# Two transformer layers in one launch: routing work shared between VectorE and GpSimd, and a rebuilt border between the layers

## What was changed

- In `route`, VectorE keeps the reductions, the scans, the comparisons and the reciprocal. The products, subtractions, the sum of exponentials, the count arithmetic, the places and the slot numbers go to a `route` of GpSimd. Two new semaphores pass work back and forth.
- The addition of 1e-6 to the norms moves from VectorE to ScalarE. The second batch of router logits (20 tiles) leaves step 0 and is split over the two halves of step 1, and VectorE takes it in step 2.
- At the border the tiles are taken in the order 7, 0, 1, 6, 2, 3, 4, 5. Mean, variance and roots are made in two halves, and the first three tiles of the second layer are normalised before the last two tiles are added.
- GpSimd multiplies the gated branches between the last scaled tiles, not after them. TensorE turns the products from round 6 on, not 5, and puts the gate logits after its tile loop.
- The spread of the filter over channels (`enter`, 8 operations) moves from ScalarE to GpSimd. The spread of the taps (`loc`, 4 operations) stays on ScalarE, but three of its four go between the tiles.

The core of the diff:

```diff
@@ -30,6 +30,9 @@
 NS = T // ST
 TURN_ORDER = [NS - 1] + list(range(NS - 1))
 PART_ORDER = [3, 0, 1, 2]
+X1_ORDER = [NS - 1, 0, 1, NS - 2] + list(range(2, NS - 2))
+FIRST = 3
+GATED_AT = 6
 LO, HI = 0, 1
 HALF = H * J * HD // 2
 ET = 2 * P
...
@@ -363,10 +388,15 @@
                 r = tiles(rstd)[:, :, :, 0]
                 link(v.reciprocal(r, r))

-            def second_var():
-
-                link(v.tensor_tensor(tmp1, rstd, rstd, ALU.mult))
-                v.tensor_tensor(var, var, tmp1, ALU.mult).then_inc(s("var_ready"), 1)
+            def second_var(tiles=all_tiles):
+
+                r, va, a1 = (tiles(x)[:, :, :, 0] for x in (rstd, var, tmp1))
+                link(v.tensor_tensor(a1, r, r, ALU.mult))
+                v.tensor_tensor(va, va, a1, ALU.mult).then_inc(s("var_ready"), 1)
+
+            def second_std(tiles):
+                r = tiles(rstd2)[:, :, :, 0]
+                v.reciprocal(r, r).then_inc(s("rstd2_ready"), 1)


             def early_stats(n):
...
@@ -439,70 +461,37 @@
                                 W["bbr_row"].unsqueeze(1).broadcast_to([P, t1 - t0, H + E0]),
                                 ALU.add).then_inc(s("logits_in"), 1)
...
-            passed = gates[:, 0:NT * E0].rearrange("p (j e) -> p j e", e=E0)
-            number = small[:, 7 * T:7 * T + NT]
-
             def route(t):

-                if t == 1:
-                    take_logits(1)
-                elif t == 2:
+                if t == 3:
                     dve.wait_ge(s("logits_in"), 2)
-                    link(v.tensor_reduce(top, lg, AX.X, ALU.max))
-                    v.tensor_tensor(m3[1], lg, over_e(top), ALU.subtract).then_inc(s("shifted"), 1)
-                    link(v.tensor_tensor(m3[0], lg, over_e(top), ALU.is_equal))
-                elif t == 3:
-                    link(v.tensor_tensor(m3[0], m3[0], desc, ALU.mult))
+                    link(v.tensor_reduce(top, router, AX.X, ALU.max))
+                    v.tensor_tensor(m3[0], router, over_e(top), ALU.is_equal).then_inc(s("route_dve"), 1)
+                elif t == 5:
+                    dve.wait_ge(s("std_ready"), 3)
+                    v.reciprocal(rstd2, rstd2).then_inc(s("rstd2_ready"), 1)
+                    dve.wait_ge(s("route_pool"), 1)
                     link(v.tensor_reduce(top, m3[0], AX.X, ALU.max))
                     v.tensor_tensor(by_expert(onehot).rearrange("p e t -> p t e"), m3[0], over_e(top),
                                     ALU.is_equal).then_inc(s("onehot_ready"), 1)
-                    dve.wait_ge(s("onehot_ready"), 1)
-                elif t == 5:
-                    dve.wait_ge(s("std_ready"), 3)
-                    v.reciprocal(rstd2, rstd2).then_inc(s("rstd2_ready"), 1)
-                elif t == 6:
-                    dve.wait_ge(s("exp_ready"), 1)
-                    link(v.tensor_reduce(top, m3[1], AX.X, ALU.add))
-                elif t == 7:
+                elif t == 8:
+                    dve.wait_ge(s("route_pool"), 2)
                     dve.wait_ge(s("rows_ready"), 1)
                     v.reciprocal(rows3[:, :, P + 1], top).then_inc(s("gate_set"), 1)
-                elif t == 8:
                     dve.wait_ge(s("ranked"), 1)
                     v.tensor_copy(ranks_sb, ps[6][:, 0:2 * T * E0]).then_inc(s("ranks_in"), 1)
                     dve.wait_ge(s("ranks_in"), 1)
                     dve.wait_ge(s("route_in"), 16)
                 elif t == 9:
-                    link(v.tensor_tensor_scan(upto, G["reset"], before_t, 0.0, ALU.mult, ALU.add))
-                    link(v.tensor_scalar(count, by_expert(upto)[:, :, T - 1], 0.5 * (ET - 1), 1.0 / ET, ALU.add, ALU.mult))
-                    link(v.tensor_scalar(count, count, 12582912.0, None, ALU.add))
-                    link(v.tensor_scalar(count, count, 12582912.0, None, ALU.subtract))
-                elif t == 10:
-                    link(v.tensor_tensor_scan(ends, G["reset"][:, 1:1 + E0], count, 0.0, ALU.mult, ALU.add))
-                    link(v.tensor_tensor(base, ends, count, ALU.subtract))
-                    link(v.tensor_scalar(base, base, float(ET), None, ALU.mult))
-                    link(v.tensor_tensor(place, upto, before_t, ALU.subtract))
+                    v.tensor_tensor_scan(upto, G["reset"], before_t, 0.0, ALU.mult, ALU.add).then_inc(s("route_dve"), 1)
                 elif t == 11:
-                    link(v.tensor_tensor(place, place, before_p, ALU.add))
-                    link(v.tensor_tensor(by_expert(place), by_expert(place),
-                                         base.unsqueeze(2).broadcast_to([P, E0, T]), ALU.add))
-                elif t == 12:
-                    link(v.tensor_tensor(place, place, onehot, ALU.mult))
-                    link(v.tensor_reduce(top, by_expert(place).rearrange("p e t -> p t e"), AX.X, ALU.add))
-                elif t == 13:
-                    v.tensor_copy(slot[:], top).then_inc(s("slots_ready"), 1)
+                    dve.wait_ge(s("route_pool"), 3)
+                    v.tensor_tensor_scan(ends, G["reset"][:, 1:1 + E0], count, 0.0, ALU.mult, ALU.add).then_inc(s("route_dve"), 1)
+                    dve.wait_ge(s("route_dve"), 3)
+                elif t == 14:
+                    dve.wait_ge(s("slots_ready"), 1)
                     link(v.tensor_tensor(passed, ends.unsqueeze(1).broadcast_to([P, NT, E0]),
                                          G["tiles"].unsqueeze(2).broadcast_to([P, NT, E0]), ALU.is_le))
-                elif t == 14:
                     link(v.tensor_reduce(number, passed, AX.X, ALU.add))
                     link(v.tensor_scalar(number, number, float(E0 - 1), None, ALU.min))
                     v.tensor_copy(expert[:], number).then_inc(s("experts_known"), 1)
@@ -518,7 +507,6 @@

             def norm_scales(g):
...
@@ -561,6 +549,8 @@
                 by_key(t, LO)
                 if t >= 1:
                     spread_miss(t - 1, HI)
+                if t == 2:
+                    take_logits(1)
                 predict(t, LO)
                 spread_miss(t, LO)
                 by_key(t, HI)
...
@@ -659,20 +649,31 @@
             for n in range(4, NS):
                 scale_o(n)

-            for i in range(NS):
+            for n, i in enumerate(X1_ORDER):
                 xi = tA[:, i * SC:(i + 1) * SC]
-                dve.wait_ge(s("wo0_done"), i + 1)
-                dve.wait_ge(s("x_biased"), i + 1)
-                v.tensor_tensor(xi, ps[4 + i % 4][:], xi, ALU.add).then_inc(s("x1_ready"), 1)
-                dve.wait_ge(s("x1_ready"), i + 1)
+                dve.wait_ge(s("wo0_done"), n + 1)
+                dve.wait_ge(s("x_biased"), n + 1)
+                v.tensor_tensor(xi, ps[(4 + n) % 8][:], xi, ALU.add).then_inc(s("x1_ready"), 1)
+                dve.wait_ge(s("x1_ready"), n + 1)
                 last = token_stats(i, tA)
-
-
+                if n == 3:
+                    link(last)
+                    mean_var(first_tiles)
+                elif n == 4:
+                    dve.wait_ge(s("std_ready"), 4)
+                    invert_std(first_tiles)
+                    second_var(first_tiles)
+                elif n == 5:
+                    dve.wait_ge(s("std_ready"), 5)
+                    second_std(first_tiles)
+                    for m in range(FIRST):
+                        normalise(TURN_ORDER[m], tA, tG).then_inc(s("xn_ready"), 1)
             link(last)
-            mean_var()
-            dve.wait_ge(s("std_ready"), 4)
-            invert_std()
-            second_var()
+            mean_var(middle_tiles)
+            dve.wait_ge(s("std_ready"), 6)
+            invert_std(middle_tiles)
+            second_var(middle_tiles)
+
...
@@ -712,14 +713,14 @@
                 conv_taps(2, m, v_acc, [ps[0], ps[1]])
                 conv_taps(1, m, x1_acc, [ps[2], ps[3]])

-            for n, i in enumerate(TURN_ORDER):
-                normalise(i, tA, tG).then_inc(s("xn_ready"), 1)
-                if n == 1:
-                    dve.wait_ge(s("std_ready"), 5)
-                    v.reciprocal(rstd2, rstd2).then_inc(s("rstd2_ready"), 1)
-                if n >= 3:
-                    gate_taps(n - 3)
-            for m in range(NS - 3, NS + 1):
+            for n in range(FIRST, NS):
+                normalise(TURN_ORDER[n], tA, tG).then_inc(s("xn_ready"), 1)
+                if n == FIRST:
+                    dve.wait_ge(s("std_ready"), 7)
+                    second_std(middle_tiles)
+                else:
+                    gate_taps(n - FIRST - 1)
+            for m in range(NS - FIRST - 1, NS + 1):
                 gate_taps(m)
...
@@ -886,7 +887,8 @@

             def norm_roots(g):
                 act.wait_ge(s("norms_summed"), g + 1)
-                a.activation(norms[:], norms[:], ACT.Sqrt).then_inc(s("norms_ready"), 1)
+                link(a.activation(norms[:], norms[:], ACT.Sqrt))
+                a.activation(norms[:], norms[:], ACT.Identity, bias=eps6).then_inc(s("norms_ready"), 1)
...
```

(209 more changed lines are left out.)

27 lines of the change are left out of this document (10 added, 17 removed).

## The computation

```python
def reference(...):                       # x: (4, 1024, 128), fp32 throughout
    x = L0_attn_x
    xn = _layernorm(x, axis=-1)
    x = x + _L0_attn_ref(xn, ...) + _L0_ffn_ref(xn, ...)
    xn = _layernorm(x, axis=-1)
    x = x + _L1_attn_ref(xn, ...) + _L1_ffn_ref(xn, ...)
    return x

def _L0_attn_ref(x, ...):                 # 16 heads of 8; short convolution over 4 positions
    q, k, v = (_short_conv(x @ W.T + b, w_conv, b_conv) for each of the three)
    beta = jax.nn.sigmoid(x @ Wbeta.T + bbeta)
    v = jax.nn.silu(v)
    k, v, q = k / (|k| + 1e-6), v / (|k| + 1e-6), q / (|q| + 1e-6)      # norms per head
    def step(S, inp):                     # the delta rule, over all positions
        pred = jnp.einsum('bhk,bhkv->bhv', k_t, S)
        S = S + b_t[..., None, None] * (k_t[..., None] * (v_t - pred)[..., None, :])
        o_t = jnp.einsum('bhk,bhkv->bhv', q_t, S)
        return (S, o_t)
    return _rmsnorm(o, norm_w) @ Wo.T + bo

def _L0_ffn_ref(x, ...):                  # 8 experts, the best one for each token
    router_probs = jax.nn.softmax(xt @ Wr + br, axis=-1)
    gates = jnp.max(router_probs, axis=-1, keepdims=True)
    onehot = jax.nn.one_hot(jnp.argmax(router_probs, axis=-1), E)
    xn = layer norm of xt with ln_g, ln_b
    y = relu(xn @ W1[idx] + b1[idx]) @ W2[idx] + b2[idx]
    return y * gates

def _L1_attn_ref(u, ...):                 # state-space filter h of 16 poles per channel
    z = rmsnorm(u, pre_norm_w) @ in_proj_w.T
    x2, x1, v = split(depthwise convolution of z over 3 positions + short_b)
    xv = x1 * v
    y = (causal convolution of xv with h + xv * D_skip) * x2
    y = y @ out_proj_w.T + u
    zm = rmsnorm(y, post_norm_w)
    return y + gelu(zm @ l1_w.T) * (zm @ l2_w.T) @ l3_w.T

def _L1_ffn_ref(...):                     # 8 low-rank experts on one shared FFN, best 2 per token
    ...
```

## Baseline

| what | before |
|---|---|
| median of 3 timed runs | 825.53 us (825.43 to 829.59) |
| profiled execution | 828.68 us, span 826.9 us |
| mean granted TensorE clock | 0.936 of full speed |
| busy: PE / PE loads / VectorE / ScalarE / GpSimd | 88% / 58% / 63% / 46% / 49% |
| in the loop, of 30 us from 90 us on: PE / VectorE / GpSimd busy | 27.17 / 29.45 / 20.85 us |
| in the loop, of 30 us from 270 us on: PE / VectorE / GpSimd busy | 22.87 / 29.05 / 26.57 us |
| at the border, of 20 us from 540 us on: PE / VectorE / GpSimd busy | 11.00 / 12.41 / 6.80 us, granted clock 0.83 |
| query products on GpSimd, L1740 | 128 of 1293 ns |
| scatter of token rows on GpSimd, L1727 | 32 of 987 ns |

### Profiler output for the unedited kernel

One profiled execution on the slowest core, in us unless ns is written; L12 is line 12 of the kernel. 1 busy time (PEld: TensorE's weight loads), 2 busy tenths in 40 slices (PEclk: granted clock), 3 DMA queues, 4 the chain that ended last, 5 costly groups with the idle time before them and its releaser, 6 DMA issues.

```text
span 826.9 us, 9595 instructions
## 1 busy us (share of the span) xinstructions
PE 730.9 (88%) x3328; PEld 476.8 (58%) x3328; DVE 522.5 (63%) x826; ACT 382.2 (46%) x663; POOL 404.8 (49%) x340
## 2 busy tenths in 40 slices
PE   3998898879998867789999996559899999998997
PEld 1654454445554534478889864326777556655665
DVE  7468998999999999819834357877577010002342
ACT  1443544244543622368764417645545565544321
POOL 1025597657988889955542235232016443455000
PEclk9998999999999989999999955688799999999999
DMA  8000002002200100685470041000000000000011
GB/s 327 1 0 1 0 2 101 1 1 75 99 17 17 63 13 20 161 200 167 138 228 5 1 158 27 0 1 1 1 1 1 0 1 1 0 1 1 25 39 39
DMA packets 25679, 40.00 MB, mean 48 GB/s; under 512 B 10840, under 2 KB 18904, under 8 KB 25184
## 3 DMA queue, kind: packets, MB, share of 16 engines
q1 hardware_dynamic: 23136, 35.16, 13.6%
q0 software_dynamic: 2496, 4.24, 1.5%
HBM read 31.45 MB, written 11.91 MB: 52 GB/s over the span
## 4 chain that ended last, share of the span: by engine, by line
PE 52%; DVE 33%; issue 6%; DMA 3%; POOL 3%; ACT 1%; SPq 1%; DVEq 0%; POOLq 0%; ACTq 0%
DVE ps L547 6%; DVE tK L554 6%; DVE tK L540 5%; PE ps L1201 5%; PE ps L1399 4%; PE state L1270 4%; PE state L1606 3%; PE state L1599 3%; PE state L1593 3%; PE ps L1615 3%; PE state L1655 3%; PE ps L1646 2%; DVE pred L594 2%; PE state L1644 2%; PE state L1348 2%
## 5 line engine op out<-in xcount | busy, mean ns | idle before, releaser
L1740 POOL TENSOR_TENSOR tI<-tJ,tDE 128x512 f32<-128x512 f32 x128 | 161.2, 1293 | 66.8 <-ACT tJ L923 66.3
L1270 PE MATMUL state<-tK,fx 128*128 128x512 f32 x256 | 130.1, 632 | 38.8 <-DVE tK L554 38.3
L923 ACT ACTIVATE tJ<-state 128x1024 f32<-128x1024 f32 x64 | 65.4, 1023 | 120.9 <-DVE tK L540 117.8
L1270 PEld LDWEIGHTS state<-tK,fx 128*128 128x128 f32 x256 | 46.6, 195 | 103.0 <-DVE tK L554 63.2
L1201 PE MATMUL ps<-tC,wt 128*128 128x512 f32 x192 | 98.4, 634 | 1.2 <-ACT tC L893 0.8
L540 DVE TENSOR_TENSOR tK<-state,tFG 128x1024 f32<-128x1024 f32 x62 | 75.3, 1215 | 11.8 <-PE state L1270 11.4
L547 DVE TENSOR_REDUCE ps<-tK 128x128 f32<-128x1024 f32 x64 | 78.4, 1225 | 1.1
L554 DVE TENSOR_TENSOR tK<-tFG,ps 128x1024 f32<-128x1024 f32 x64 | 77.8, 1215 | 1.1
L1284 PEld LDWEIGHTS ps<-fx,tI 128*128 128x128 f32 x512 | 57.7, 141 | 18.9 <-issue 16.4
L1820 POOL TENSOR_TENSOR tK<-tJ 128x512 f32<-128x512 f32 x28 | 34.6, 1266 | 62.0 <-PE ps L1615 54.4
L1284 PE MATMUL ps<-fx,tI 128*128 128x128 f32 x512 | 61.2, 273 | 2.0 <-ACT tFG L928 2.0
(11 more groups left out here) (272 smaller groups left out, 1464.2 us busy)
## 6 DMA issues: line engine op xcount, KB each, us to landing
tBH<-experts SPq DMA_DIRECT2D x12, 514.5 KB, 4.3
tDE<-experts SPq DMA_DIRECT2D x11, 514.5 KB, 4.5
xs<-blank SPq DMA_DIRECT2D x1, 2990.0 KB, 16.0
tBH<-xs SPq DMA_DIRECT2D x1, 2080.0 KB, 9.5
tA<-x SPq DMA_DIRECT2D x4, 512.0 KB, 6.7
tA<-x SPq DMA_DIRECT2D x1, 2048.0 KB, 7.6
tJ<-maps SPq DMA_DIRECT2D x2, 1024.0 KB, 10.0
tBH<-y SPq DMA_DIRECT2D x1, 2048.0 KB, 8.7
```

The costliest lines, as they stand in the source:

```text
L923: a.activation(copies[t % 2][:, hf * HALF:(hf + 1) * HALF], state[:, hf * HALF:(hf + 1) * HALF], ACT.Copy).then_inc(s(f"state_copied{hf}"), 1)
L1270: last = t_.matmul(state[:, c:c + SC], lhsT=F["nident"], rhs=outer[:, c:c + SC], start=False, stop=True, skip_group_check=True)
L1740: last = g.tensor_tensor(out, half(copies[t % 2], hf)[:, :, n * HD:(n + 1) * HD, :], q.unsqueeze(2).broadcast_to([P, H // 2, HD, HD]), ALU ...
```

## A guess before measuring

VectorE was taken to bound the loop nearly throughout, and a VectorE, GpSimd and ScalarE chain the border, with TensorE at a lowered clock. 825.5 - 21 - 9 = 795.5, with 3 given back: 799 us, range 789 to 811.

## On the chip

Change in run time: -2.4%.

The changed kernel took 806.37 us (median of 4 runs, 806.08 to 807.65) beside 825.89 us before: a ratio of 0.9757, 95% interval 0.9727 to 0.9787. In a later series on a chip whose runs spread more, the same pair gave 0.9713 (0.9669 to 0.9757). So it is 2.4 to 2.9% faster. The forecast was 799 us in a range of 789 to 811: the way and the range held, and the gain was forecast 7 us too large.

The account below looks back on a forecast made before the run.

Parts of the forecast that it names:

- VectorE sets the loop and its small operations come off the time: Delta-rule loop: VectorE sets the step nearly throughout; some 24 us come off VectorE, of which the loop gives 21 us.
- The start, 3 us for twenty tiles of logits moved out of step 0: Loop start: logits stood on the chain for 4.38 us in step 0; TensorE nearly full next step, so 3 us.
- 13 us between there and the scatters: Loop before the scatter starts: GpSimd has room for the routing taken off VectorE, so 13 us are gained.
- 5 us behind the start of the scatters: Loop from the scatter on: GpSimd has little idle time, so of the norm additions there only about 5 us show.
- 3 us given back for new waits between GpSimd and VectorE: Allowance against the summed gains: new waits between GpSimd and VectorE cost 3 us.
- The border, 9 us for waits for started taps: Border: of 13.3 us of VectorE waits for started taps, from products behind all scaled tiles, 9 us go.
- the taps start hardly sooner: Border: first normalised tiles come about 4 us earlier, but second-half roots behind first taps on ScalarE leave taps hardly sooner.
- The strongest way to slower, routing on GpSimd delaying scatters and state copies: Loop and border: routing delays scatters and state copies by 12 us, lowered clock eats the rest: 831 us; slower 0.03.

## Review

### Why the forecast had the way right and the border wrong

The kernel is faster because VectorE set the step of the delta-rule loop and two kinds of small work were taken off it. With the routing put back on VectorE alone its last product in the loop started 12.3 us later, and the kernel took 0.988 of the time before against 0.971 to 0.976 for the whole change. With the addition of 1e-6 to the norms put back alone that product started 11.6 us later, and the kernel took 0.987. With only the loop changed and the whole border as before it took 802.7 us beside 828.9 us before and 806.3 us for the whole change: the loop carries all of the gain, and the border as rebuilt gave nothing and likely returned some of it.

- **That VectorE sets the loop and its small operations come off the time: right.** The forecast counted 21 us for the loop. In the profiled executions the first expert tile came 22.9 us sooner, and the median with the loop changed alone was 26 us under before on a noisier chip.
- **The start, 3 us for twenty tiles of logits moved out of step 0: right in kind, 4.4 us at step 2.** In step 1 VectorE had waited 6.3 us before its second product by the key; now no wait there is over 1.2 us. Of the 4.4 us, 1.9 came back in step 2, where VectorE waited for the logits themselves. This part was not tried alone.
- **13 us between there and the scatters: it was 12.0 us** (steps 2 to 15, 129.3 to 117.3 us). The fourteen routing operations had taken VectorE 10.6 us, five of them 1.2 to 1.4 us each beside GpSimd's products, and they were worth about that. GpSimd did the same work in 7.6 us inside its idle time.
- **5 us behind the start of the scatters, since GpSimd would take the loop over: right, 6.5 us.** VectorE's list got 8.6 us shorter from step 15 on, and 2.1 us of it were lost at the end, where TensorE waited for GpSimd's last query products. With four query scalings of 1.07 us left out on GpSimd that wait of 2.6 us closed. The median fell by 3.1 us, which is not clear of noise.
- **3 us given back for new waits between GpSimd and VectorE: they did not come.** From 50 to 330 us VectorE waits for GpSimd once, for 0.3 us, and not for the routing.
- **The border, 9 us for waits for started taps: the step that failed.** The waits did close, from 13.3 to 0.7 us. With the gated products between the scaled tiles as the only change of the border, the kernel took 796.4 us against 802.7 with the old border, 6.2 us less, so the mechanism was right and its size 9 for 6. But the forecast counted the rest of the rebuilt border at nothing ("the taps start hardly sooner"), and it cost more than that gain: the first tap came 5.7 us later after the first residual sum than before, 30.1 for 24.4. That the time still fell within the forecast's range is in part luck: the loop gave no less than was counted, and the 3 us given back for new waits were not needed there.
- **What made it later.** ScalarE's list had the roots of the second half of tiles behind the first two rounds of started taps. Those wait for projections on TensorE, and the projections for the last residual sum, because the sums now use their PSUM banks. VectorE stood 5.9 us for the roots. With only those roots moved ahead of the started taps the wait was 0.4 us, the first tap came at 24.6 us, and the kernel took 799.1 us, ratio 0.9611 (0.9561 to 0.9661) against 0.9713 (0.9669 to 0.9757). That settles it as the main cost of the border. The forecast had named this order of the roots, and read from it only that no gain would come, not how long the wait would be.
- **The gate logits behind the taps are a smaller matter, as far as the traces tell.** VectorE's wait for them grew from 2.5 to 7.2 us. With them put back between the projections the trace's border was 81.9 us, with them behind the taps 82.4 to 82.8: they mostly change places with waits for taps. Put back, the kernel took 803.4 us, ratio 0.9693, which is not clear of the whole change's, and 3.7 of the 4.5 us by which its profiled execution was shorter lay ahead of the border.
- **The strongest way to slower, routing on GpSimd delaying scatters and state copies: it did not come.** GpSimd had 66 us of waits for ScalarE's copies in the loop, and still has 37.

What stays open is how much the router logits' new place and the filter's spread on GpSimd did by themselves; neither was tried alone.

### What to carry to other kernels

A small VectorE operation beside a busy GpSimd is priced by its duration in the trace, not by its size: seven additions on 128x128 values cost 10.7 us, and putting them back from ScalarE cost 11.6 us at VectorE's last product, 9.5 of which reached the experts. The rest is the time by which GpSimd ends the loop once VectorE's list is shorter. When a stage is rebuilt to close one wait, lay out each engine's list from the first instruction and price every wait that another engine's order now puts ahead of the chain; here one pair of 0.3 us roots, behind two rounds of started taps in ScalarE's list, put the first tap 5 us later, about what the closed wait gave.

### What the runs showed of the hardware

- The same VectorE addition on SBUF operands lasted from 0.22 to 3.33 us beside GpSimd. Twice, in steps 21 and 25, it started inside a run of four GpSimd products and ended with the run, after 3.33 and 3.31 us; in step 17 it started inside a run of two and ended 1.15 us before the run did. The loop's large operations, products with one operand in PSUM and reductions of 1024 elements, stayed at 1.16 to 1.23 us beside the same GpSimd work.
- The same code can differ by 4 us, with the granted clock differing. With the loop changed and the border old, the stretch from the first output projection to the turns of the filter's output took 104.2 us in one profiled execution and 108.4 in another. From 553 to 573 us in the shorter, and from 551 to 571 us in the longer, the clock was 0.91 and 0.71. TensorE's second batch of gate logits took 4.04 us in the shorter and 6.83 in the longer:

```profile
550.05 4.04 PE L1488 MATMUL ps<-wt,tC 128*128 128x8 f32 x32
```

```profile
547.80 6.83 PE L1488 MATMUL ps<-wt,tC 128*128 128x8 f32 x32
```

In both, TensorE had been idle for 7.04 us some 20 us earlier. A difference of 4 us between two traces of such a border is therefore no evidence for an edit.
